# One 288-column score matmul for the one-block groups of two heads, with a new order of groups and keys

**Profile.** The page is one execution under the profiler, slowest core; times in us unless marked ns, Lnnn a source line. Parts: engine busy times, 40 slices in busy tenths (PEclk is TensorE's granted clock), DMA queues, the critical chain, the costliest instruction groups (busy, mean ns, idle before and its releaser), DMA issues.

```text
span 1572.2 us, 32996 instructions
## 1 busy us (share of the span) xinstructions
PE 1387.1 (88%) x10065; PEld 1198.9 (76%) x10065; DVE 1122.8 (71%) x3665; ACT 774.7 (49%) x1609; POOL 905.3 (58%) x1778
## 2 busy tenths in 40 slices
PE   5197499789999999999999999999999999989964
PEld 4144377579888888988988898898888888878843
DVE  5673376457878878877887887887788687744765
ACT  1101144346656666665665666566566565532321
POOL 3387477636545565574565557466455676723653
PEclk9999699989999999999999999999999999999997
DMA  7414123240000000000000000000000000012221
GB/s 242 158 40 147 59 69 82 68 130 10 5 8 15 9 16 14 10 10 17 10 7 14 15 8 17 11 10 11 9 18 5 10 23 9 10 34 71 73 79 42
DMA packets 67196, 62.53 MB, mean 40 GB/s; under 512 B 10840, under 2 KB 53955, under 8 KB 67026
## 3 DMA queue, kind: packets, MB, share of 16 engines
q1 hardware_dynamic: 58834, 45.22, 9.4%
q0 software_dynamic: 8192, 15.23, 3.5%
HBM read 32.88 MB, written 25.17 MB: 37 GB/s over the span
## 4 chain that ended last, share of the span: by engine, by line
PE 53%; DVE 14%; POOL 13%; issue 10%; POOLq 3%; ACT 3%; DMA 2%; DVEq 1%; SPq 0%; ACTq 0%
PE sa L1806 13%; PE sc L1784 10%; PE mb L1813 9%; PE tr L1795 7%; POOL x_slots L683 5%; DVE kept L1353 3%; DVE top L1343 3%; POOL attn L810 2%; PE mb L1974 2%; PE sc L1786 2%; POOL x_slots L785 1%; POOLq L691 1%; POOL ht L701 1%; PE sc L1962 1%; PE tr L1642 1%
## 5 line engine op out<-in xcount | busy, mean ns | idle before, releaser
L810 POOL TENSOR_SCALAR attn<-kept,rden 128x128 f32<-128x128 f32 (+3 forms) x512 | 286.5, 560 | 404.8 <-DVE rden L1357 329.0
L1806 PE MATMUL sa<-wv,attnT 128*128 128x128 f32 x2560 | 382.0, 280 | 11.1 <-ACT wv L979 10.3
L1343 DVE MAX8 top<-sc 128x8 f32<-128x144 f32 (+3 forms) x512 | 263.0, 514 | 173.6 <-PE sc L1786 171.0
L1784 PE MATMUL sc<-k_hl,x_hl 128*128 128x272 f32 (+3 forms) x1920 | 365.8, 310 | 1.5 <-issue 1.5
L1806 PEld LDWEIGHTS sa<-wv,attnT 128*128 128x128 f32 x2560 | 326.4, 192 | 39.5 <-ACT wv L979 39.2
L1003 ACT ACTIVATE attnT<-tr 128x128 f32<-128x128 f32 (+3 forms) x512 | 223.8, 437 | 266.8 <-PE tr L1795 255.2
L997 ACT ACTIVATE ex<-sc,nmax 128x144 f32<-128x144 f32 (+3 forms) x512 | 276.5, 540 | 88.5 <-DVE nmax L1345 80.8
L1784 PEld LDWEIGHTS sc<-k_hl,x_hl 128*128 128x128 f32 x1920 | 282.8, 191 | 14.0 <-issue 2.2
L1353 DVE SCALAR_TENSOR_TENSOR kept<-sc,top,ex 128x144 f32<-128x144 f32 (+3 forms) x512 | 289.2, 565 | 1.9 <-issue 1.1
L1795 PE MATMUL tr<-ident,attn 128*128 128x128 f32 x1280 | 228.8, 277 | 25.9 <-POOL attn L810 23.5
L1795 PEld LDWEIGHTS tr<-ident,attn 128*128 128x128 f32 x1280 | 139.4, 142 | 34.5 <-POOL attn L810 31.2
(11 more groups left out here) (315 smaller groups left out, 1964.0 us busy)
## 6 DMA issues: line engine op xcount, KB each, us to landing
x_slots<-sg SPq DMA_DIRECT2D x1, 4608.0 KB, 17.0
y_pick<-x_slots SPq DMA_DIRECT2D x18, 256.0 KB, 3.1
y_slots<-wv SPq DMA_DIRECT2D x18, 256.0 KB, 2.4
x_slots<-sg SPq DMA_DIRECT2D x1, 2560.0 KB, 23.3
attn<-L_ffn_W SPq DMA_DIRECT2D x16, 128.0 KB, 4.0
fb<-L_ffn_b SPq DMA_DIRECT2D x2, 1024.0 KB, 6.9
xn_xn<-arena SPq DMA_DIRECT2D x8, 256.0 KB, 2.3
fb<-L_ffn_W SPq DMA_DIRECT2D x8, 256.0 KB, 5.8
```

Source lines behind the costliest of these rows:

```text
L810: pool.tensor_scalar(dst, src[:, NM:NM + P * (t + 1)], rden[:, t:t + 1], 1.0, ALU.mult, ALU.mult).then_inc(attn_ready.sem, 1)
L1343: dve.max(top8[:, t, :], src).then_inc(top_done.sem, 1)
L1784: pe.matmul(dst[:, lo:hi], x_hl[:, a, t * P:(t + 1) * P], k_hl[:, m, k, lo:hi], start=(i == 0), stop=(i == 2 and hi < w), skip_group_check ...
L1806: ins = pe.matmul(sa[:, t * C:(t + 1) * C], src[:, j * P:(j + 1) * P], wv[:, j, k, :], start=False, stop=False, skip_group_check=True)
```

**Starting point.**

| | before |
|---|---|
| median of three runs | 1576.91 us |
| profiled execution, its time / its span | 1573.92 us / 1572.2 us |
| busy: TensorE, VectorE, GpSimd, ScalarE | 1387.1, 1122.8, 905.3, 774.7 us |
| mean granted clock of TensorE | 0.971 of full speed |
| 500 to 1300 us, busy of 200 us: TensorE / VectorE / ScalarE / GpSimd | 193 / 159 / 122 / 120 us |
| 1480 to 1572 us, of 92 us: TensorE / VectorE / ScalarE | 58.0 / 57.6 / 20.1 us |

**Reference program.**

```python
# layer 0, attention: 16 heads, 16 memory slots each, heads mixed before and after the softmax
dots = einsum('bhid,bhjd->bhij', q, k) * scale          # j runs over 16 memory slots + 512 tokens
dots = einsum('bhij,hk->bkij', dots, pre_proj)
dots = where(causal, mask_value, dots)                  # a query block sees its own and earlier blocks
thresh = top_k(dots, 8)[0][..., -1:]
attn = softmax(where(dots < thresh, mask_value, dots))
attn = einsum('bhij,hk->bkij', attn, post_proj)
s = einsum('bhij,bhjd->bhid', attn, v) @ Wo + bo
# layer 0, gate: 2 of 8 experts, silu(h1 * h3) @ W2, mixed, then @ Wf + bf
g = silu(L0_ffn(layernorm(x)));  x = x + s * g
# layer 1: channel attention on layernorm(xn), and 2 of 8 experts with a capacity
xn = layernorm(x);  x = x + L1_attn(xn) * silu(L1_ffn(xn))
```

**Patch.** The groups of a pair of heads come in another order of query blocks (`T_OF`): block 1, 3, 2, 0 of the first head, then 0, 3, 2, 1 of the second, so that the two 144-column groups stand side by side. They are scored by three matmuls of 288 columns that read the keys of both heads, in place of six of 144. The score slots rotate over three PSUM banks, some buffers are doubled, and VectorE takes both groups' maxima together. The keys of both heads are made earlier, two groups from the values on either side, and the values at groups 1 and 5. In the prologue half of the normalisation goes to ScalarE, and the split of the first experts' weights is done after the folds, from one load, its low part by VectorE and no longer by GpSimd. In the last stage the normalisation `hnorm` and the first half of `take_z` go from VectorE to ScalarE, and the slots of some gates are moved.

```diff
+T_OF = (1, 3, 2, 0, 0, 3, 2, 1)
...
-        raw13 = attn[:, 0:2 * T].rearrange("p (i n) -> p i n", i=2)
+        raw13 = arena[:, 0:4096].rearrange("p (e n) -> p e n", e=E0)
...
-        def score_slot(u):
-
-            t = u % NT
+        def score_slot(b, u):
+
+            i = u % UNITS
+            t = T_OF[i]
             n = NM + P * (t + 1)
             if n > 512:
                 return sc[:, 0:2, :].rearrange("p a n -> p (a n)")[:, 512 - NM - 256:512 - NM - 256 + n], n
-            return bank(2 + t)[:, 0:n], n
-
-        def keep_slot(a, u):
-            return a[:, KEEP_AT[u % NT]:KEEP_AT[u % NT + 1]]
-
-        def turn_slot(a, u):
-            return a[:, TURN_AT[u % NT]:TURN_AT[u % NT + 1]]
+            turn_ = 5 * ((b * NIT * UNITS + u) // UNITS) + {0: 0, 2: 1, 3: 2, 4: 2, 6: 3, 7: 4}[i]
+            at = n if i == 4 else 0
+            return bank(2 + turn_ % 3)[:, at:at + n], n
+
+        def bank_of(b, u):
+
+            return bank(2 + (5 * ((b * NIT * UNITS + u) // UNITS) + 2) % 3)
...
-            for e in range(2, E0):
-                sp.wait_ge(w13_split, e - 1)
-                for i, w in enumerate((W1, W3)):
-                    sp.dma_start(raw13[:, e % 2, i * HID0:(i + 1) * HID0], w[e]).then_inc(raw_in[e % 2], 16)
             sp.wait_ge(chunk_read.sem, chunk_read.at(0, 8 * HC))
             sp.wait_ge(su_pe, R_COPIED)
+            for i, w in enumerate((W1, W3)):
+                sp.dma_start(raw13[:, :, i * HID0:(i + 1) * HID0], w.rearrange("e c h -> c e h")).then_inc(raw_in, 16)
             for i, b_ in enumerate((b1, b3)):
                 sp.dma_start(b13_b[:, :, i * HID0:(i + 1) * HID0],
                              b_.rearrange("(a e) n -> a e n", a=1).to_broadcast([P, E0, HID0])).then_inc(biases_in, 16)
+            sp.wait_ge(w13_split, E0)
             sp.dma_start(x1_all.rearrange("p b (t c) -> p (b t) c", c=C), x.rearrange("b (t p) c -> p (b t) c", p=P)
                          ).then_inc(x1_in, 16)
...
-            for e in range(E0):
-                pool.wait_ge(w13_high, e + 1)
-                pool.tensor_tensor(w13_hl[:, e, 1, :], raw13[:, e % 2, :], w13_hl[:, e, 0, :], ALU.subtract
-                                   ).then_inc(w13_split, 1)
...
+            def normal0(r):
+                act.wait_ge(nbias0_ready, 1)
+                for t in range(r * NT, (r + 1) * NT):
+                    xb = xn_all[:, r, (t % NT) * C:(t % NT + 1) * C]
+                    ins = act.activation(xb, xb, ACT.Identity, bias=nbias0[:, t - BLOCKS // 2:t - BLOCKS // 2 + 1],
+                                         scale=rstd[:, t:t + 1])
+                ins.then_inc(xn0b_ready, 1)
...
+            act.wait_ge(raw_in, 32)
+            for e in range(E0):
+                act.activation(w13_hl[:, e, 0, :], raw13[:, e, :], ACT.Copy).then_inc(w13_high, 1)
...
+            def hnorm(r):
+                if r >= 2:
+                    act.wait_ge(hT_ps.sem, r - 1)
+                for t in range(NT):
+                    ins = act.activation(hn[r % 2][:, t, :], xn_all[:, r, t * C:(t + 1) * C], ACT.Identity,
+                                         bias=nbias1[:, r, t:t + 1], scale=rstd1[:, r, t:t + 1])
+                ins.then_inc(hn_ready.sem, 1)
+
+            def half_z(r):
+                act.wait_ge(taken[r % 3].sem, 16 * PICKS * (r // 3 + 1))
+                if r >= 2:
+                    act.wait_ge(out_ready.sem, r - 1)
+                for t in range(NT):
+                    ins = act.activation(z[r % 2][:, t * C:(t + 1) * C], y_pick[r % 3][:, 0, t, :], ACT.Copy,
+                                         scale=p_pick[:, r, t:t + 1])
+                ins.then_inc(z_half.sem, 1)
...
+            for e in range(E0):
+                dve.wait_ge(w13_high, e + 1)
+                dve.tensor_tensor(w13_hl[:, e, 1, :], raw13[:, e, :], w13_hl[:, e, 0, :], ALU.subtract).then_inc(w13_split, 1)
...
                 for it in range(NIT):
                     for u in range(UNITS):
                         v = it * UNITS + u
-                        top(b, v + 1, v)
+                        for j in {3: (3, 4), 4: (5,), 5: ()}.get(u, (u,)):
+                            top(b, it * UNITS + j + 1, it * UNITS + j)
                         if it == NIT - 1 and u == 7 and not last:
                             x_lows(b + 1)
-                        if u == 1:
+                        if v == 1:
+                            keys_low(b, 0, 1)
+                        if u == 0 and it:
                             keys_low(b, it, 1)
-                        if u == 5 and it + 1 < NIT:
+                        if u == 4 and it + 1 < NIT:
                             keys_low(b, it + 1, 0)
-                        if v:
-                            keep(b, v, v - 1)
+                        for j in {4: (3, 4), 5: ()}.get(u, (u - 1,)):
+                            if it or j >= 0:
+                                keep(b, it * UNITS + j + 1, it * UNITS + j)
                         if (it, u) in GATE_AT:
...
-            def hnorm(r):
-                dve.wait_ge(rstd1_ready.sem, rstd1_ready.at(r, 1))
-                if r >= 2:
-                    dve.wait_ge(hT_ps.sem, r - 1)
-                for t in range(NT):
-                    ins = dve.tensor_scalar(hn[r % 2][:, t, :], xn_all[:, r, t * C:(t + 1) * C], mv1[:, r, t, 0:1],
-                                            rstd1[:, r, t:t + 1], ALU.subtract, ALU.mult)
-                ins.then_inc(hn_ready.sem, 1)
...
                 dve.wait_ge(taken[r % 3].sem, 16 * PICKS * (r // 3 + 1))
-                for t in range(NT):
-                    dve.tensor_scalar(z[r % 2][:, t * C:(t + 1) * C], got[:, 0, t, :], p_pick[:, r, t:t + 1], None, ALU.mult)
-                dve.drain()
+                dve.wait_ge(z_half.sem, r + 1)
...
             def scores(b, n, u):
-                t = u % NT
-                it, k = u // UNITS, u % UNITS // NT
-                dst, w = score_slot(u)
-                if u % NT == 0:
-                    pe.wait_ge(g_ready[k].sem, g_ready[k].at(b, it + 1))
-                    pe.wait_ge(*misc_left(b, it, f"keys{k}"))
+                i = u % UNITS
+                it, k = u // UNITS, i // NT
+                if i == 4:
+                    return
+                dst, w = score_slot(b, u)
+                for k_ in {0: (0,), 3: (1,)}.get(i, ()):
+                    pe.wait_ge(g_ready[k_].sem, g_ready[k_].at(b, it + 1))
+                    pe.wait_ge(*misc_left(b, it, f"keys{k_}"))
                 pe.wait_ge(kept_ready.sem, kept_ready.at(b, n - 4))
+                t = T_OF[i]
+                at = slice(t * P, (t + 1) * P)
+                if i == 3:
+                    other, _ = score_slot(b, u + 1)
+                    both = bank_of(b, u)[:, 0:2 * w].rearrange("p (k n) -> p k n", k=2)
+                    for j, (a, m) in enumerate(PARTS):
+                        pe.matmul(both, x_hl[:, a, at], k_hl[:, m, 0:2, 0:w], start=(j == 0), stop=False,
+                                  skip_group_check=True)
+                    pe.matmul(dst[:, w - P:w], ident_h[:, :], causal[:, :], start=False, stop=True,
+                              skip_group_check=True).then_inc(sc_ready.sem, 1)
+                    pe.matmul(other[:, w - P:w], ident_h[:, :], causal[:, :], start=False, stop=True,
+                              skip_group_check=True).then_inc(sc_ready.sem, 1)
+                    return
                 cut = w if w <= 512 else w - 256
                 for lo, hi in ((0, cut), (cut, w)):
                     if lo == hi:
                         continue
-                    for i, (a, m) in enumerate(PARTS):
-                        pe.matmul(dst[:, lo:hi], x_hl[:, a, t * P:(t + 1) * P], k_hl[:, m, k, lo:hi],
-                                  start=(i == 0), stop=(i == 2 and hi < w), skip_group_check=True)
+                    for j, (a, m) in enumerate(PARTS):
+                        pe.matmul(dst[:, lo:hi], x_hl[:, a, at], k_hl[:, m, k, lo:hi],
+                                  start=(j == 0), stop=(j == 2 and hi < w), skip_group_check=True)
...
@@ -1888,10 +1954,6 @@
                     for u in range(UNITS):
                         v = it * UNITS + u
                         scores(b, v + 1, v)
-                        if u == 3:
-                            guard = values(b, it, 0, guard)
-                        if u == 7 and it + 1 < NIT:
-                            guard = values(b, it, 1, guard)
                         if it == 0 and u < 3:
                             if tail:
                                 if u == 0:
@@ -1912,10 +1974,14 @@
                                           start=True, stop=False, skip_group_check=True)
                             if v >= 4:
                                 attend(b, v - 3, v - 4)
-                        if u == 0:
-                            guard = keys(b, it, 1, guard, not tail)
-                        if u == 4:
```

(137 more changed lines are left out.)

23 lines of the change are left out of this document (9 added, 14 removed).

**Forecast.** The prediction took the main loop to be bound by TensorE's order of work. From 1576.9 us it took 40 for the loop, 8 for the prologue and 7 for the end: about 1522 us, range 1498 to 1552.

**After the run.** The edit cost 2.6% of the run time.

The changed kernel takes 1617.13 us (median of 8 runs, 1614.33 to 1619.81) against 1576.25 us before: a ratio of 1.0259, with a 95% interval of 1.0244 to 1.0275. It is 41 us slower; 1522 us had been forecast.

What follows compares the result with a forecast made beforehand.

Steps and rivals of the forecast that it cites:

- The step that failed: Main loop: TensorE, busy 193 us of every 200, bounds it by order of work; what it no longer issues or awaits is time.
- The wait for GpSimd before the transposes: Main loop, before TensorE's transposes: the wait of 29.2 us stays.
- The wait for the low part of the next keys before the values: Main loop, second head's values wait for low keys behind a 528-column group's maximum: 0.2 to 0.3 us per pair, 15 us.
- The merged matmul: Main loop: two 144-column groups become one of 288, taking about as long as one; 0.4 us in 64 pairs, 25 us.
- the wait before the attend matmuls: Main loop: values made at groups 1 and 5 stand three groups ahead; of 39.2 us waiting, some 30 us go.
- Prologue and last stage: Prologue: 8 us gained, scatter 7 to 9 us earlier; at the end VectorE's chain loses normalising and weighing work, 7 us.
- The forecast's strongest way to a slower kernel: Main loop: VectorE, at 159 us of 200, falls behind; 1 us more per pair, 64 us, giving 1586 us; slower: 0.05.

**Why the prediction was wrong.**

The forecast of 1522 us missed the time of 1617 us and its sign, and it missed in the main loop alone, where 40 us were to go and 61 came.

**The step that failed** is the first: because TensorE is busy 193 us of every 200, the loop is bound by TensorE's order of work, so that what TensorE no longer issues is time. In the changed loop weight loads ran for 899.8 us against 916.7 before, and TensorE's time without one rose from 138.9 to 216.7 us: it waited for work that the other engines hand back. Two terms of the sum were mis-sized by this. The wait for GpSimd before the transposes, kept at 29.2 us, measured 90.7 us. The wait for the low part of the next keys before the values, put at 15 us, measured 42.4 us. Runs that undid one part each show two causes of nearly the same size.

**Main cause: one maximum in VectorE's fixed order, 35 us.** A group is one head's block of 128 queries. For each group VectorE takes a maximum as soon as TensorE has the scores, and later a keep, which zeroes what is under the eighth largest and sums the rest. After the pair of 144-column groups, VectorE's next instruction was the maximum of the second head's 528-column group, whose scores TensorE had not issued yet; the low part of the next keys and the keeps of the pair, ready or nearly so, stood behind it. In one pair of heads VectorE stood still for 1.51 us ahead of that maximum, with the keys' high part in place 0.66 us before the gap began, and TensorE then waited 0.65 us for the low keys. With this maximum alone moved behind them, the kernel went from 1617.1 to 1582.1 us, VectorE's idle time ahead of 528-column maxima from 96.0 to 14.8 us, and TensorE's wait for the low keys from 42.4 to 12.9 us. The forecast had named this very place, the low keys behind a 528-column maximum ahead of the second head's values, and priced it too low, at 0.2 to 0.3 us per pair. By the timeline the idle time there was 31.0 us, or 0.5 us per pair, and 1.4 us with the maximum moved; another 11.6 us stood before the first head's values, which the forecast left out, and stayed. The Trainium skill, in TensorE: Matmul & The Clock Gate, section on the array's architectural detail, says that VectorE's and ScalarE's queues are strictly first in, first out; the trace agrees: in that pair the low keys, whose input was in place at 879.35 us, began at 882.35 us, right behind the maximum.

**Second cause: the order of the query blocks, 32 us.** With the pair taken apart and one maximum and one keep at every step, the kernel took 1596.5 us in the order 1, 3, 2, 0, 0, 3, 2, 1 and 1564.3 us in the order 0, 1, 2, 3 twice; the banks and buffers of the groups had to change with it, and what they do alone was not tried. TensorE's idle time before transposes was 98 us in the new order and 54 us in the old. More than half of the difference stands before one group, the second head's 400-column one: 39.8 against 16.0 us. A likely reason is what TensorE has to do in between. By the timelines of these two kernels, 500 to 1300 us, TensorE has 5.1 us of matmuls between the mask of a 400-column group and its transposes in the old order, and as much in the new one for the first head's group, but 4.3 us for the second head's. That group's transposes waited 0.59 us each time, those of the 400-column groups in the old order 0.20 us. This slack is not the whole reason: in the new order the first group of a pair, 272 columns wide, has 6.1 us of matmuls ahead of its transposes and still waits 0.34 us. What holds that one up stays open.

**The merged matmul: shorter work, hardly any time.** The forecast had 25 us, 0.4 us for each of 64 pairs, "all on the path". A 288-column group took 0.5 us from its first weight load to its mask where two of 144 took 0.8, so 0.3 us was there to save and not 0.4. With the merged matmul taken apart in place, the time went from 1617.1 to 1619.5 us only, within the noise: weight loads ran 20 us longer and TensorE was idle 19 us less. So where TensorE waits for the other engines anyway, its saved time turns into waiting. With the maximum moved, the merged kernel was 14 us faster than the one in the same order of blocks with the pair taken apart (1582.1 against 1596.5 us); these two differ in the paired maxima, keeps and banks as well, so what merging alone is worth there was not measured.

**The new places of keys and values: the wait went, the time stayed.** The forecast took 30 us off for the wait before the attend matmuls (the times-the-values step) and put 15 us on for the low keys. The wait for the evacuated values went entirely. But with nothing but these places changed in the old loop, and prologue and last stage as changed, the idle time before the attend matmuls fell by 32 us, from 38.7 to 6.3, and as much came back: 13.6 us before the values and 19.0 us before the transposes. The kernel took 1564.3 us against 1558.1 with the whole old loop: not a gain of 15 us but a loss of 6. All the idle time in that loop is 2.9 us more, so most of the loss is not in waits: weight loads ran 6.6 us longer in all, and why stays open.

**Prologue and last stage: near the forecast.** 8 us were forecast for the prologue and 7.7 measured; the scatter began 9.6 us earlier (66.95 against 76.52 us). For the last stage 7 us were forecast and 10.1 measured after the last expert matmul. With the old loop put back and these two kept, the kernel took 1558.1 us, 19 us faster than before and the fastest kernel measured here. The two were not run one by one.

**The other side.** The forecast's strongest way to a slower kernel was that VectorE falls behind, with two maxima and two keeps back to back and every key on its way to a value, at a chance of 0.05 and a time of 1586 us. It named the right engine and the right keys, and both numbers were too low. Its mechanism was another one: VectorE did not run out of time, it was busy 151 us of 200 in the changed kernel against 159 before, and stood waiting with ready work behind; and taking the paired maxima and keeps apart did not help by itself (1596.5 us against 1582.1 with only the one maximum moved). One way through the loop, each step measured: 1055.2 us with the old one, +9.5 for the places of keys and values, +33.4 for the order of blocks, -13.7 for the pair with the maximum moved, +32.0 for that maximum put ahead: 1116.4 us. Taken in another order, the shares could differ.

**What to carry to other kernels.**

When groups are merged or reordered, write down every in-order engine's queue anew, and ask of each instruction whether what stands behind it is ready sooner than what it waits for; here one entry in a table of steps cost 35 us of 1617. A matmul saved is worth its duration only where TensorE does not wait in the same stretch: here TensorE was busy for 96% of the stretch and VectorE for 80%, and the 17 us of work taken from TensorE came back as waits. A group's chain over other engines needs TensorE work between its two ends to cover it. The runs agree for one group of the pair and not for another, so take as a first guess, not as shown, that wide groups want heavy steps behind them.

**What the runs showed of the hardware.**

A 288-column group of three fp32r matmuls took 0.51 us from its first weight load to its mask (the median of 64), against 0.40 us for one of 144 columns in the kernel before (the median of 128): twice the columns, a quarter more time. Two timeline lines of the changed kernel:

```profile
892.62 0.43 PEld L1838 LDWEIGHTS sc<-k_hl,x_hl 128*128 128x128 f32 x3
...
893.13 0.10 PEld L1840 LDWEIGHTS sc<-causal,ident_h 128*128 128x128 bf16 x1
```

What stands ahead counts as much as the columns. With the old order of blocks and the new places of keys and values, a 144-column group mostly comes right behind the three 512-column matmuls that make keys, and then took 0.52 us in the median; behind attend matmuls, in the kernel before, it took 0.40 us.

The two groups of a pair share a PSUM bank, and the code lets VectorE begin the first maximum only when both masks are in, ScalarE the first exponential only after both maxima, and VectorE the first keep only after both exponentials. The Trainium skill, PSUM — Partial Sum Buffer, section on bank collisions, says that two engines must not be in one bank on the same partitions at once, even at other columns; no run here shows such a collision.
